# Softmax sums turned and inverted on 128 partitions, first maxima between other units, and DMA issues split between SyncE and ScalarE

### What does this kernel compute?

```python
# x (2, 256, 512), ctx (2, 512, 512); Wq (16*96, 512), Wk, Wv (4*96, 512), Wo (512, 16*96); M = 1792
h = layernorm(x)
q = (h @ Wq.T).reshape(b, 256, 16, 96)
k, v = [(concat([ctx, h], axis=1) @ W.T).reshape(b, 768, 4, 96) for W in (Wk, Wv)]
attn = softmax(q . k / sqrt(96))              # 4 query heads share a key head
x = x + tanh(g_xattn) * ((attn @ v).reshape(b, 256, 1536) @ Wo.T)
Wg, Wu, Wd = [NF4_CODE[codes] * absmax_of_each_64 for each of gate, up, down]
h = layernorm(x)
x = x + tanh(g_ffn) * ((silu(h @ Wg.T) * (h @ Wu.T)) @ Wd.T)
```

### Which lines change?

The row of sums is no longer inverted in place. One position after the copy, TensorE turns it with four transposes of one column into four columns of bank 5 (behind the 256 that the leading scores use), VectorE inverts 128 x 4 elements into a tile of its own, and SyncE sends that tile to DRAM and from there to 96 partitions. TensorE waits with the turn for the copy and for the last maximum, and with the next leading scores for the inverse. Key unit 3 moves behind the first leading scores, so that key units 3, 4 and 5 stand between the first four maxima; the units behind them are reordered. The value half of the first projection chunk is loaded ahead of the first context chunk and the key half behind it. Stores of weights and loads of codes and scales are issued by ScalarE. Output projections, one transpose item and the rounding of query weights move by a position or so.

```diff
--- before.py
+++ after.py
@@ -69,8 +69,8 @@
 UNITS = [("v", t, t) for t in range(CT)] + [("k", j, CT + j) for j in range(OC)]
 UNITS += [("x", 0, 7), ("x", 1, 0), ("v", 4, 1), ("v", 5, 2), ("v", 6, 3), ("kx", 0, 4), ("kx", 1, 5), ("kx", 2, 6),
           ("vx", 0, 7), ("vx", 1, 0), ("x", 2, 1), ("x", 3, 2), ("v", 7, 3), ("q", 0, 4), ("q", 1, 5), ("q", 2, 6),
-          ("k", 3, 7)]
-LEAD_UNITS = [("k", 4, 0), ("k", 5, 1), ("kx", 3, 2), ("kx", 4, 3), ("kx", 5, 6), ("vx", 2, 7), ("vx", 3, 2)]
+]
+LEAD_UNITS = [("k", 3, 7), ("k", 4, 0), ("k", 5, 1), ("vx", 2, 2), ("vx", 3, 3), ("kx", 3, 6), ("kx", 4, 7), ("kx", 5, 2)]
 FIRST = CT + OC
 NU = len(UNITS) + len(LEAD_UNITS)
 UNIT_AT = {unit[:2]: u for u, unit in enumerate(UNITS + LEAD_UNITS)}
@@ -80,9 +80,9 @@
 
 Q_AT = {q: PERIOD * (q // OC - 1) + q % OC - (q // OC > 1) for q in range(OC, NQ)}
 ITEMS = [(at, 0, "q", q) for q, at in Q_AT.items()]
-WO_AT = [PERIOD * n + 13 - 4 * (n == GROUPS - 1) for n in range(GROUPS)]
+WO_AT = [PERIOD * n + 14 - (n == GROUPS - 2) - 5 * (n == GROUPS - 1) for n in range(GROUPS)]
 ITEMS += [(WO_AT[n] + r, 1, "wo", BR * n + r) for n in range(GROUPS) for r in range(BR)]
-ITEMS += [(33, 1, "x2", 0), (36, 1, "x2", 1), (53, 1, "x2", 2), (53, 2, "x2", 3)]
+ITEMS += [(34, 1, "x2", 0), (36, 1, "x2", 1), (53, 1, "x2", 2), (53, 2, "x2", 3)]
 ITEMS.sort()
 ITEM = {item[2:]: n for n, item in enumerate(ITEMS)}
 
@@ -98,10 +98,10 @@
 POSITIONS = NCH + NS
 MAX_AT = {0: (0, 1), 1: (2, 3), 2: ()}
 
-COPY_AT, NORM_AT = LATE = tuple(KC - 1 + LAG + i for i in (0, 3))
-CLOSE = dict(zip(LATE, (NCH, NCH + 2)))
-
-WQ_HI, WQ_LO = [[max(Q_AT[q] - lead, 0) if q in Q_AT else None for q in range(NQ)] for lead in (4, 3)]
+COPY_AT, INVERT_AT, NORM_AT = LATE = tuple(KC - 1 + LAG + i for i in (0, 1, 3))
+CLOSE = dict(zip(LATE, (NCH, NCH, NCH + 2)))
+
+WQ_HI, WQ_LO = [[max(Q_AT[q] - lead, 0) if q in Q_AT else None for q in range(NQ)] for lead in (3, 2)]
 
 
 def at_block(k, lead):
@@ -176,6 +176,7 @@
         gates = sb(fixed, "gates", [P, 2], F32)
         gate_tanh = sb(fixed, "gate_tanh", [P, 2], F32)
         negmax = sb(fixed, "negmax", [P, 2, TILES], F32R)
+        rden = sb(fixed, "rden", [P, 2, TILES], F32)
         code_in = sb(fixed, "code_in", [P, HELD, FW], I32)
         scale_in = sb(fixed, "scale_in", [P, 2, FW], F32)
 
@@ -232,6 +233,7 @@
         x_in = [sem(f"x_in{b}") for b in range(B)]
         g_in, wo_in = sem("g_in"), [sem(f"wo_in{i}") for i in range(2)]
         wkv_in = [sem(f"wkv_in{c}") for c in range(DC)]
+        k0_in = sem("k0_in")
         ctx_in = [sem(f"ctx_in{i}") for i in range(B * DC)]
         wq_in = [sem(f"wq_in{i}") for i in range(WQ_RING)]
         wf_in = [sem(f"wf_in{m}") for m in range(MT)]
@@ -249,7 +251,7 @@
         wf_hi, wf_lo, item_hi = sem("wf_hi"), sem("wf_lo"), sem("item_hi")
         mx_done, max_done, st_done, exp_done = sem("mx_done"), sem("max_done"), sem("st_done"), sem("exp_done")
         pv_done, o_copied, rden_done, o_normed = sem("pv_done"), sem("o_copied"), sem("rden_done"), sem("o_normed")
-        o_pieces = sem("o_pieces")
+        o_pieces, den_done = sem("o_pieces"), sem("den_done")
         bent, w_ready = sem("bent"), sem("w_ready")
         g_done, u_done, y_done = sem("g_done"), sem("u_done"), sem("y_done")
         sg_done, h_done, h_hi, h_lo, res_done = [sem(n) for n in ("sg_done", "h_done", "h_hi", "h_lo", "res_done")]
@@ -294,7 +296,8 @@
             if b:
                 return [ctx_part]
             cols = (slice(KV * HD, 2 * KV * HD), slice(0, KV * HD))
-            w_part = [(wkv[:, :, c, s], wkv_raw[:, 1, c, s], wkv_in[c]) for s in cols]
+            arrived = (wkv_in[c], wkv_in[c] if c else k0_in)
+            w_part = [(wkv[:, :, c, s], wkv_raw[:, 1, c, s], a) for s, a in zip(cols, arrived)]
             return [w_part[0], ctx_part, w_part[1]]
 
         def f32(ap):
@@ -381,7 +384,7 @@
                 sp.wait_ge(rden_done, n + 1)
                 if n >= 2:
                     sp.wait_ge(rB_in[n % 2], 16 * (n // 2))
-                sp.dma_start(sums[n % 2:n % 2 + 1], oS[HD:HD + 1, n % 2, :]).then_inc(sums_out[n % 2], 16)
+                sp.dma_start(sums[n % 2].rearrange("(p t) -> p t", t=TILES), rden[:, n % 2, :]).then_inc(sums_out[n % 2], 16)
 
             def spread_reciprocals(n):
 
@@ -389,8 +392,11 @@
                 sp.dma_start(rB[:, n % 2, :], sums[n % 2:n % 2 + 1].to_broadcast([HD, 512])).then_inc(rB_in[n % 2], 16)
 
             for c in range(DC):
-                sp.dma_start(wkv_raw[:, 1, c, :], wkv_t[c]).then_inc(wkv_in[c], 16)
+                first = slice(0 if c else KV * HD, 2 * KV * HD)
+                sp.dma_start(wkv_raw[:, 1, c, first], wkv_t[c, :, first]).then_inc(wkv_in[c], 16)
                 load_ctx(c, 0)
+                if c == 0:
+                    sp.dma_start(wkv_raw[:, 1, c, 0:KV * HD], wkv_t[c, :, 0:KV * HD]).then_inc(k0_in, 16)
                 if c == 1:
                     load_x(0)
             for c in range(DC):
@@ -408,19 +414,12 @@
                 load_wq(sp, q)
             put_row(0)
             for k in range(POSITIONS):
-                n = at_block(k, COPY_AT)
                 if k % KC == 1 and k // KC + 1 < BLOCKS:
                     put_row(k // KC + 1)
+                n = at_block(k, INVERT_AT)
                 if n is not None:
                     put_reciprocals(n)
                     spread_reciprocals(n)
-                for i in range(MT):
-                    if k == DONE_AT[i] + 2:
-                        store_chunk(sp, i)
-                        if i + HELD < MT:
-                            load_codes(sp, i + HELD)
-                    if k == DONE_AT[i] + 4 and i + 2 < MT:
-                        load_scales(sp, i + 2)
                 for q in range(WQ_RING + 2, NQ):
                     if k == Q_AT.get(q - WQ_RING, -1) + 1:
                         load_wq(sp, q)
@@ -515,6 +514,8 @@
                     pe.wait_ge(item_out, ITEM["q", OC * (n // 2) + OC - 1] + 1)
                 if TILES * n + t:
                     pe.wait_ge(max_done, TILES * n + t)
+                if n >= KC and t == 0:
+                    pe.wait_ge(rden_done, n - 2)
                 q = queries(n, qT[0], slice(0, HD)).rearrange("d (p t) -> d p t", t=TILES)[:, :, t]
                 for o, keys in ((bank[:, 4, :], slice(0, 512)), (bank[:, 5, 0:KEYS - 512], slice(512, KEYS))):
                     mm = pe.matmul(o, q, kT[b][0][0:HD, g, keys], start=True, stop=True)
@@ -555,6 +556,18 @@
                                    stop=t == KT - 1)
                 mm.then_inc(pv_done, 1)
 
+            def turn_sums(n):
+
+                pe.wait_ge(o_copied, n + 1)
+                pe.wait_ge(max_done, min(TILES * (n + 3), TILES * BLOCKS))
+                if n:
+                    pe.wait_ge(rden_done, n)
+                for t in range(TILES):
+                    mm = pe.transpose(bank[:, 5, 256 + t:257 + t],
+                                      oS[HD:HD + 1, n % 2, :].rearrange("d (p t) -> d p t", t=TILES)[:, :, t],
+                                      ident[HD:HD + 1, HD:HD + 1])
+                mm.then_inc(den_done, 1)
+
             def gate_up(t):
                 m, batches = STAGES[t]
                 cols = cols_of(t)
@@ -563,6 +576,8 @@
                     pe.wait_ge(item_out, ITEM["x2", BR * batches[0] + BR - 1] + 1)
                 if t == 0:
                     pe.wait_ge(max_done, TILES * BLOCKS)
+                if t == 1:
+                    pe.wait_ge(rden_done, BLOCKS)
                 if t >= 2:
                     pe.wait_ge(h_done, t - 1)
                 for part, done in ((0, g_done), (1, u_done)):
@@ -621,6 +636,9 @@
                         values(late)
                 if t >= 0:
                     gate_up(t)
+                n = at_block(k, INVERT_AT)
+                if n is not None:
+                    turn_sums(n)
                 if tiles:
                     leading_scores(following, tiles[0])
                 items(k, 0)
@@ -697,6 +715,13 @@
                         act.wait_ge(h_done, t - 1)
                     act.activation(sg[:, t % 2, cols_of(t)], bank[:, 4 + t % 2, cols_of(t)], ACT.Silu
                                    ).then_inc(sg_done, 1)
+                for i in range(MT):
+                    if k == DONE_AT[i] + 2:
+                        store_chunk(act, i)
+                        if i + HELD < MT:
+                            load_codes(act, i + HELD)
+                    if k == DONE_AT[i] + 4 and i + 2 < MT:
+                        load_scales(act, i + 2)
                 for q in range(OC + 1, NQ):
                     if k == WQ_HI[q]:
                         round_wq(q)
@@ -797,8 +822,10 @@
                 dve.tensor_copy(oS[:, n % 2, :], bank[0:HD + 1, 6, :]).then_inc(o_copied, 1)
 
             def invert_sums(n):
-                dve.wait_ge(o_copied, n + 1)
-                dve.reciprocal(oS[HD:HD + 1, n % 2, :], oS[HD:HD + 1, n % 2, :]).then_inc(rden_done, 1)
```

(4 more changed lines are left out.)

### Where does the old version spend its time?

One profiled execution on the slowest core, in us unless ns is written; L12 is line 12 of the kernel. 1 busy time (PEld: TensorE's weight loads), 2 busy tenths in 40 slices (PEclk: granted clock), 3 DMA queues, 4 the chain that ended last, 5 costly groups with the idle time before them and its releaser, 6 DMA issues.

```text
span 457.0 us, 5330 instructions
## 1 busy us (share of the span) xinstructions
PE 427.1 (93%) x2008; PEld 332.5 (73%) x2008; DVE 290.3 (64%) x393; ACT 284.3 (62%) x279; POOL 174.4 (38%) x118
## 2 busy tenths in 40 slices
PE   4999888989999999999897999899799899999997
PEld 4999777666776776767665766465798798888875
DVE  3888565568776775885788876574659534533434
ACT  4455979299695778855966757699462379423010
POOL 5012034054771672926657526538363030400000
PEclk9999999989999999999999999899989999999999
DMA  8960102655543746328635308534854247330002
GB/s 285 312 186 1 47 23 70 228 149 147 201 111 118 226 176 181 115 85 274 251 76 234 89 6 286 201 107 126 294 173 140 68 159 257 138 129 10 0 1 92
DMA packets 20185, 65.95 MB, mean 144 GB/s; under 512 B 4784, under 2 KB 4784, under 8 KB 20160
## 3 DMA queue, kind: packets, MB, share of 16 engines
q1 hardware_dynamic: 20160, 65.61, 44.8%
HBM read 53.48 MB, written 12.09 MB: 143 GB/s over the span
## 4 chain that ended last, share of the span: by engine, by line
PE 62%; DVE 22%; DMA 6%; ACT 6%; issue 3%; SPq 1%; POOL 0%; DVEq 0%
PE bank L442 14%; PE bank L444 13%; PE bank L443 13%; PE bank L554 10%; DVE oS L801 7%; PE bank L520 4%; DVE negmax L789 3%; ACT code_in L667 3%; PE bank L540 3%; PE bank L536 3%; PE bank L537 3%; DMA qT_hi<-negmax 2%; DVE qT_hi L779 2%; DVE xres L771 1%; DMA wf_raw<-ffn_weights 1%
## 5 line engine op out<-in xcount | busy, mean ns | idle before, releaser
L667 ACT ACTIVATE code_in<-code_in 128x1536 f32<-128x1536 f32 (+1 forms) x112 | 165.9, 1484 | 1.3
L897 POOL TENSOR_TENSOR scale_in<-code_in,scale_in 128x1536 f32<-128x1536 f32 x14 | 50.0, 3570 | 117.3 <-ACT code_in L667 117.3
L554 PE MATMUL bank<-prob,v 128*97 128x512 f32 x192 | 91.7, 602 | 0.0
L789 DVE TENSOR_REDUCE negmax<-bank 128x1 fp32r<-128x768 f32 x64 | 61.1, 955 | 35.5 <-PE bank L520 35.2
L692 ACT ACTIVATE prob<-bank 128x1024 f32<-128x1024 f32 x48 | 48.6, 1013 | 39.0 <-PE bank L540 38.8
L442 PE MATMUL bank<-xT_hi,wf 128*128 128x256 f32 (+1 forms) x160 | 53.7, 336 | 3.9 <-DVE wf L758 3.3
L801 DVE RECIPROCAL oS<-oS 1x512 f32<-1x512 f32 x16 | 53.6, 3349 | 0.5
L520 PEld LDWEIGHTS bank<-kT_hi,qT_hi 96*128 96x128 f32 x128 | 36.9, 313 | 22.4 <-DVE negmax L789 12.2
L444 PE MATMUL bank<-xT_hi,wf 128*128 128x256 f32 (+1 forms) x160 | 53.1, 332 | 0.0
L443 PE MATMUL bank<-xT_lo,wf 128*128 128x256 f32 (+1 forms) x160 | 53.0, 332 | 0.0
L520 PE MATMUL bank<-kT_hi,qT_hi 96*128 96x512 f32 (+1 forms) x128 | 46.3, 444 | 6.6 <-DVE negmax L789 6.0
(11 more groups left out here) (102 smaller groups left out, 850.5 us busy)
## 6 DMA issues: line engine op xcount, KB each, us to landing
code_in<-in_codes SPq DMA_DIRECT2D x14, 768.0 KB, 6.7
scale_in<-in_absmax SPq DMA_DIRECT2D x28, 384.0 KB, 6.2
ffn_weights<-scale_in SPq DMA_DIRECT2D x14, 768.0 KB, 4.6
wf_raw<-ffn_weights SPq DMA_DIRECT2D x14, 768.0 KB, 4.9
wq_raw<-in_wq_t SPq DMA_DIRECT2D x24, 256.0 KB, 6.3
wo_raw<-in_wo_t SPq DMA_DIRECT2D x7, 768.0 KB, 7.8
rB<-softmax_sums SPq DMA_DIRECT2D x16, 192.0 KB, 3.2
ctx_raw<-in_ctx_t SPq DMA_DIRECT2D x8, 256.0 KB, 8.1
```

The lines of the kernel that those rows point to most:

```text
L554: mm = pe.matmul(bank[0:HD + 1, 6, :], v[b][:, t, g, :], prob[:, k % RING, a, :], start=t == 0, stop=t == KT - 1)
L667: act.activation(src.bitcast(F32), src if j == 0 else src.bitcast(F32), ACT.Prelu, bias=bias, scale=scale, alpha=alpha).then_inc(bent, 1)
L789: dve.tensor_reduce(negmax[:, n % 2, t:t + 1], bank[:, 4:6, :].rearrange("p a n -> p (a n)")[:, 0:KEYS], AX.X, ALU.max, negate=True).then_ ...
L897: pool.tensor_tensor(scale_in[:, i % 2, :], code_in[:, i % HELD, :].bitcast(F32), scale_in[:, i % 2, :], ALU.mult).then_inc(w_ready, 1)
```

### How long did it take before?

| | |
|---|---|
| time, median of 3 runs | 457.83 us (456.56 to 458.02) |
| profiled execution | 459.06 us, span 457.0 us |
| granted TensorE clock, mean | 0.989 |
| TensorE matmuls busy | 427.1 us (93%) |
| VectorE busy | 290.3 us (64%) |
| ScalarE busy | 284.3 us (62%) |
| GpSimd busy | 174.4 us (38%) |
| chain that ended last | PE 62%, DVE 22%, DMA 6%, ACT 6%, issue 3%, SP queue 1% |

### Did it help?

Run time went up by 1.4%.

| | before | after |
|---|---|---|
| time, median of 22 runs | 457.92 us (454.21 to 462.64) | 463.99 us (459.51 to 468.54) |
| ratio | | 1.0141, 95% interval 1.0119 to 1.0163: slower by 1.4% |
| profiled execution; its span | 459.06 us; 457.0 us | 462.19 us; 460.4 us |
| TensorE matmuls busy | 427.1 us | 435.6 us |
| VectorE busy | 290.3 us | 246.4 us |

Executions more than 1.5% above the fastest of the same kernel are slow runs: every ratio here leaves them out, while medians and ranges keep them, so a ratio can differ by some tenths of a per cent from that of the medians.

The account below looks back on a forecast made before the run. TensorE was taken to bound the kernel where the change acts. Terms -3 - 4 - 0.5 + 5 + 0.5 = -2 us on 457.8, with a further 1.8 us from fewer ties, gave 454.0 us, range 447.5 to 462.0.

Parts of the forecast that it names:

- the gain booked for the early units: Early, three long units between the first four maxima shorten TensorE's waits; included in the 3 us, not sized separately.
- 3 us of shorter waits: Ahead of the leading scores TensorE stands 6.6 us, 6.0 us of it for a maximum; 3 us counted as gained.
- the 5 us for the transposes: On TensorE, 64 one-column transposes at an estimated 0.08 us each, a cost of 5 us in all.
- TensorE bounds the kernel: Where the change acts, TensorE is busy 24.69 of 25 us, so shorter VectorE pays only where TensorE stands still.
- The two halves of the first chunk: At the start, asking for half of the first projection chunk less ahead of the context gains about 0.5 us.
- ScalarE's issues: ScalarE issues about 50 transfers and waits for GpSimd's products and stores while feeding every exponential; a cost of 0.5 us.
- the handover: From attention to feed-forward, short inverse and store-free queue start a weight load some 3 us earlier; with clock, 4 us gained.
- fewer ties with VectorE's evictions between items: Between items, TensorE is tied less to VectorE's evictions; a further gain of 1.8 us.
- The strongest adverse case: Transposes drain TensorE, waiting for copy and maximum, 0.8 us sixteen times instead of 0.3; ScalarE's waits delay exponentials: 463 us.

### Why was the prediction wrong?

Forecast was 454.0 us, faster; measured was 463.99 us, slower by 1.4%. The step that failed is the gain booked for the early units, which stood among 3 us of shorter waits with no cost set against it. A second step was mis-sized, the 5 us for the transposes, and two gains came out small or not at all.

**The main cause is the new order of the early units, which the forecast had booked as a gain.** With the list of units of before put back and all else as changed, the kernel took 458.66 us, 1.0010 of the kernel before (0.9974 to 1.0045) instead of 1.0141. So the turns, dear as they are, and the rest of the change cancel, and the order is what is left; the order alone, in the kernel before, was not run. The forecast looked at one wait only, that of the leading scores for the maxima, and here it was right: against that run the changed kernel waits 1.96 us less for them (0.59 instead of 0.64 + 1.91 us). Not asked was what the moved units had been doing in their old places.

- Key unit 3 had filled 2.8 us of the time in which ScalarE and VectorE evict the queries that the first leading scores read. Without it TensorE stands still for 3.38 us instead of 0.63. The first leading scores in the changed kernel and, below, with the old list (start us, us, what, idle before):

```profile
50.28 1.00 PE L521 MATMUL bank<-kT_hi,qT_hi 96*128 96x512 f32 x2 [3.38 <-DVE qT_lo L773]
50.15 0.71 PE L521 MATMUL bank<-kT_hi,qT_hi 96*128 96x512 f32 x2 [0.63 <-DVE qT_lo L773]
```

- Behind that hole TensorE runs at 1.2 instead of 2.4 GHz for a while (granted clock 0.84 in the stretch from 46 to 57 us, 1.00 with the old list): the first leading scores took 1.00 instead of 0.71 us, the key unit behind them 3.9 instead of 2.8, together 1.4 us.
- The key units of the second batch's latents (kx 3 to 5) now come last. ScalarE must evict them, with steps of the dequantization of 1.4 us in between, before it rounds the weights of the first query item. ScalarE in the changed kernel (start us, us, what):

```profile
68.35 0.75 ACT L696 CAST kT_hi<-bank 96x256 fp32r<-96x256 f32 x2 [0.41 <-PE bank L443]
69.00 1.48 ACT L685 ACTIVATE code_in<-code_in 128x1536 f32<-128x1536 f32 x1
70.51 0.75 ACT L696 CAST kT_hi<-bank 96x256 fp32r<-96x256 f32 x2
71.28 1.49 ACT L685 ACTIVATE code_in<-code_in 128x1536 f32<-128x1536 f32 x1
72.79 0.74 ACT L696 CAST kT_hi<-bank 96x256 fp32r<-96x256 f32 x2
73.56 0.20 ACT L702 ACTIVATE gate_tanh<-gates 128x2 f32<-128x2 f32 x1
73.67 0.60 ACT L664 CAST wq<-wq_raw 128x512 fp32r<-128x512 f32 x1
```

  TensorE is through with the scores at 72.9 us and gets GpSimd's low part of the query weights at 75.8: a hole of 2.86 us instead of 0.80. Before, the last two units were value units, which VectorE evicts and ScalarE does not touch.

2.75 + 1.4 + 2.06 - 1.96 = 4.2 us, close to the 3.95 us by which the first values start later than with the old list, and the ends of the two traces are 4.3 us apart. By the ratios the order costs 6.0 us, give or take 2 us. With key unit 3 alone back in front, the first hole was gone, but the second stayed at 2.85 us with a clock of 0.83 behind it; the first values came 1.4 us earlier, and the kernel was still at 1.0102 of before (1.0065 to 1.0139).

**The transposes were mis-sized.** Forecast was 0.08 us for each, 5 us for all 64, from transposes of 128 columns at 0.11 us. Measured were 0.12 us from one start to the next, 0.18 from the last to what follows, and 0.1 to 0.2 us lost on either side of the four: 0.78 us a block, some 12 us of TensorE in all. Over four blocks in which TensorE never waits, the kernel with the turns also falls behind the one without them by 0.78 us a block. One column cost no less here than 128 did, and the ends of the short group were not hidden. The Trainium skill ("TensorE: Matmul & The Clock Gate", section "LDWEIGHTS (loading the stationary operand)") says that the time of a weight load goes by its columns and not by its rows, and gives columns / 1.2 in nanoseconds, an estimate of 107 ns for these 128; the spacing of 0.12 us agrees. Leaving the turns out of the changed kernel gave 1.4%, 6.5 us at the end, since other waits then came up. That kernel keeps the short inverse, so this is the price of the turns without what they bring. In the kernel before, the turn with its short inverse gave 1.0059 (1.0014 to 1.0104), 2.7 us, and by the means of all executions 0.2% only: VectorE's saved time, 50.7 us of busy, repaid most of the turns, and hardly all of them.

**Right:** that TensorE bounds the kernel, so that a shorter VectorE is worth little: VectorE lost 44 us of busy time and TensorE's share in the steady stretch rose from 24.69 to 24.97 us of 25, the turns included. Shorter waits for maxima were there too: they fell from 6.0 to 1.7 us, by 4.3 us, where 3 us were forecast. The two halves of the first chunk gave 1.0 us, from a wait of 6.2 to 5.2, where 0.5 was forecast. ScalarE's issues, put at 0.5 us, do not stand out of the noise: with SyncE issuing all, the kernel stood at 1.0104 (1.0035 to 1.0173) instead of 1.0141 (1.0119 to 1.0163).

**Half right: the handover.** Forecast was 4 us, from the short inverse, from a load queue without stores, and from the clock. The hole ahead of the first feed-forward matmuls went from 2.4 to 0.4 us and the clock from 0.93 to 1.00, and the changed kernel's lag shrank from 5.5 us at the last values to 3.3 us at the third activation and behind it: 2.2 us. By the traces the queue is the smaller part of it: with SyncE issuing the stores again the hole stayed at 0.4 us and the lag shrank by 1.7 us.

**Not there: fewer ties with VectorE's evictions between items.** The forecast added 1.8 us for them and named no row. The six short waits of items for VectorE's residual, 1.7 us in all, are gone; but a single one of 2.35 us for the transposed residual has come with the moved items, where 0.18 us had been.

**Not seen in the forecast:** in the kernel before, ScalarE waits for query weights from DRAM around 85 us; TensorE then stands still for 1.8 us, with a clock of 0.86 from 92 to 104 us. With the turn alone in the kernel before the 1.8 us are still there. With the rounding one position later they are gone, and the lag falls from 3.1 us at the first values to 0.3 us at those of position 4. At the values of position 12 it is 3.8 us again. Three turns are about 2.3 us of that, and in the same stretch TensorE stands still for 1.75 us at 115.7 us for a row of maxima, a transfer that took 4.75 us, with a clock of 0.93 from 104 to 128 us. The late transfer goes with ScalarE's issues: at this block it took 4.6 to 4.8 us in the five traces in which ScalarE issues the stores and codes, and 1.9 us in the three in which SyncE does. But late rows are in the kernel before too (4.97 us at 216 us), no run changed this transfer by itself, and the whole effect of the issues on the time stays within the noise.

The strongest adverse case was named as turns of 0.8 us a block, because they drain TensorE and wait for VectorE's copy and maximum, and with ScalarE's issues it led to 463 us. The size came true, at 0.78 us, but not its reason: TensorE waited 0.2 us in all ahead of the 64 transposes, and it is their spacing and the ends of the groups that cost. That 463 lies so near to the 464 us measured is luck, since what brought the kernel there was the order of the units, which the case does not name.

### What carries over to other kernels?

Before a piece of work is moved on the bounding engine, ask what wait it fills where it stands and whose in-order queue it is put in front of where it goes: the waits it shortens are only one of three terms. A handful of tiny matmuls on a saturated TensorE costs their weight loads and both ends of the group, here 0.78 us for four single columns, and trading 3.35 us of an engine with room against it was no gain. And where a long operation is taken away and positions are moved after it, the two belong together: with the long reciprocal put back alone, behind the moved items, this kernel took 484.89 us, 1.0587 of the kernel before.

### What did the runs show of the hardware that was not expected?

VectorE's operations on one column (128 x 1), which took 0.15 to 0.16 us while GpSimd was idle, took 1.22, 1.19 and 3.34 us when GpSimd's tensor operations ran beside them, each ending within 0.05 us of GpSimd's instruction, in the run with the row's reciprocal put back. The Trainium skill ("SBUF — State Buffer", section "SBUF: two separate sides") says that a VectorE operation with two SBUF inputs and a GpSimd operation that reads SBUF share a pair of ports under an exclusive lock, held for the whole instruction; the trace agrees, since each of the three takes two inputs from SBUF.

A hole in TensorE's work is followed by a stretch at half clock in some cases and not in others: behind 3.38 us there was one, behind 2.86 us in the changed kernel there was none (clock 1.00 from 70 to 80 us), and behind 2.85 us at the same place, with key unit 3 in front, there was (0.83). Shorter holes had one too: 1.77 us in the kernel before (0.86 from 92 to 104 us) and 1.75 us in the changed kernel (0.93 from 104 to 128 us), while 1.67 us at the same place with key unit 3 in front had none (1.00). So the length of the hole alone does not decide it here.
